# Attention over a masked graph: earlier masks, shared copies of turned tiles, and another bank for the output projection

**Profile.** One profiled execution on the slowest core, in us unless ns is written; L12 is line 12 of the kernel. 1 busy time (PEld: TensorE's weight loads), 2 busy tenths in 40 slices (PEclk: granted clock), 3 DMA queues, 4 the chain that ended last, 5 costly groups with the idle time before them and its releaser, 6 DMA issues.

```text
span 2243.8 us, 37962 instructions
## 1 busy us (share of the span) xinstructions
PE 1953.9 (87%) x9575; PEld 950.7 (42%) x9582; DVE 1656.1 (74%) x2686; ACT 1400.5 (62%) x2118; POOL 1378.1 (61%) x817
## 2 busy tenths in 40 slices
PE   4977676299999999999999999999999999999995
PEld 3543222144444444444444444444444444444442
DVE  2548996777776776777677677767767776776776
ACT  3214444376776676677667667766766776676773
POOL 0026997266766675666667566666756666665663
PEclk9979998599999999999999999999999999999997
DMA  7100000054454353445434344544435454444543
GB/s 188 38 0 0 0 0 1 9 103 84 86 102 76 75 96 74 92 82 102 77 75 93 74 94 80 102 77 77 91 74 98 77 102 79 80 89 77 98 80 70
DMA packets 635424, 166.90 MB, mean 74 GB/s; under 512 B 631920, under 2 KB 633200, under 8 KB 635376
## 3 DMA queue, kind: packets, MB, share of 16 engines
q1 hardware_dynamic: 628672, 160.90, 38.2%
q10 hardware_dynamic: 6704, 5.40, 0.8%
HBM read 13.13 MB, written 2.10 MB: 7 GB/s over the span
## 4 chain that ended last, share of the span: by engine, by line
PE 65%; issue 13%; DVE 8%; POOL 6%; SPq 4%; DMA 2%; ACT 1%; DVEq 1%; POOLq 0%; ACTq 0%
PE ps L819 17%; PE ps L849 11%; PE ps L845 10%; PE ps L830 8%; PE ps L863 5%; PE ps L879 3%; POOL adjT L1548 2%; PE ps L632 2%; DVE masked L1360 2%; DVE y_lo L1389 2%; PE ps L856 2%; POOL tmp_d L1544 2%; PE ps L870 2%; SPq L272 2%; SPq L269 1%
## 5 line engine op out<-in xcount | busy, mean ns | idle before, releaser
L1360 DVE CUSTOM_DVE_ANT_0 masked<-ps,adj_mask,cur_scale 128x1024 f32<-128x1024 f32 x576 | 736.6, 1279 | 41.4 <-PE ps L819 26.3
L1593 POOL TENSOR_TENSOR d_lo<-probs,d_hi 128x1024 f16<-128x1024 f32 x288 | 614.5, 2137 | 189.2 <-ACT d_hi L456 171.9
L1585 POOL TENSOR_SCALAR zm<-zc 128x512 f32<-128x512 f32 x144 | 276.4, 1919 | 431.9 <-issue 307.1
L1372 DVE COPY pt<-ps 128x1024 f32<-128x1024 f32 x288 | 352.5, 1224 | 255.6 <-PE ps L830 254.8
L447 ACT ACTIVATE probs<-masked,neg_max 128x1024 f32<-128x1024 f32 x288 | 329.9, 1145 | 282.4 <-DVE neg_max L1360 282.2
L447 ACT ACTIVATE probs<-masked,shift 128x1024 f32<-128x1024 f32 x288 | 328.2, 1140 | 145.1 <-PE ps L830 80.1
L819 PE MATMUL ps<-ax,y_hi 128*128 (+1 forms) x1152 | 345.6, 382 | 30.4 <-DVE neg_max L1360 28.9
L819 PE MATMUL ps<-ax,y_lo 128*128 (+1 forms) x1152 | 344.9, 381 | 0.0
L830 PE MATMUL ps<-ident,probs 128*128 128x128 f32 x2304 | 302.3, 274 | 38.9 <-DVE pt L1372 36.8
L456 ACT ACTIVATE d_hi<-probs 128x1024 f16<-128x1024 f32 x288 | 304.4, 1057 | 30.9 <-ACT probs L447 10.6
L830 PEld LDWEIGHTS ps<-ident,probs 128*128 128x128 f32 x2304 | 264.5, 141 | 114.6 <-DVE pt L1372 63.0
(11 more groups left out here) (252 smaller groups left out, 2306.3 us busy)
## 6 DMA issues: line engine op xcount, KB each, us to landing
pt_hi<-d_hi SPq DMA_TRANSPOSE x288, 3.2
pt_lo<-d_lo SPq DMA_TRANSPOSE x288, 3.3
adjT<-in_adjT ACTq DMA_DIRECT2D x8, 512.0 KB, 11.7
tmp_d<-in_adj SPq DMA_DIRECT2D x8, 512.0 KB, 3.4
x_nat<-in_x SPq DMA_DIRECT2D x8, 256.0 KB, 7.3
out<-x SPq DMA_DIRECT2D x4, 512.0 KB, 4.5
w_all<-in_WhT ACTq DMA_DIRECT2D x2, 256.0 KB, 6.1
w_out<-in_W_out ACTq DMA_DIRECT2D x2, 256.0 KB, 7.1
```

The lines of the kernel that those rows point to most:

```text
L1360: nc.vector.tensor_tensor_reduce(out=masked[:, t % 2, :], in0=ps[:, 2 * (t % 2):2 * (t % 2) + 2, :].rearrange("p a b -> p (a b)"), in1=adj ...
L1372: nc.vector.tensor_copy(pt[:, :, t % 4 * P:t % 4 * P + P], ps[:, 4:6, :].rearrange("p a (m n) -> p (a m) n", n=P)).then_inc(s("copied"), 1)
L1585: g.tensor_scalar(zm[:, cc, :], zc[:, cc, :], 0.0, -0.99, ALU.min, ALU.mult).then_inc(s("zm"), 1)
L1593: g.tensor_tensor(d_lo[:, t, :], probs[:, t, :], d_hi[:, t, :], ALU.subtract).then_inc(s("d_lo"), 1)
```

**Starting point.**

| | us |
|---|---|
| median of 3 runs (2246.75 to 2251.23) | 2247.04 |
| the profiled execution, its own time | 2245.62 |
| its span in the trace | 2243.8 |
| TensorE matmul busy (share of the span) | 1953.9 (87%) |
| VectorE busy | 1656.1 (74%) |
| ScalarE busy | 1400.5 (62%) |
| GpSimd busy | 1378.1 (61%) |

**Task.**

```python
def gat_layer(x, graph, W, b):
    h = x @ W
    s = jnp.einsum('bnd,bmd->bnm', h, h) * graph
    s = jnp.where(s == 0.0, NEG_INF, s)
    a = jax.nn.softmax(s, axis=2)
    return jnp.einsum('bnm,bmd->bnd', a, h) + b

heads = jax.vmap(lambda W, b: gat_layer(flow_x, graph, W, b))(Wh, bh)
cat = jnp.moveaxis(heads, 0, 2).reshape(B, N, H * D)
x = jax.nn.leaky_relu(cat, negative_slope=0.01)
out = gat_layer(x, graph, W_out, b_out)
```

**Change tried.** The mask of a tile is issued one step `t` earlier on VectorE (tile `t + 2` in step `t`). The copy of a turned tile is split: VectorE takes bank 4, ScalarE bank 5, each with its own semaphore, and the turn's two halves wait for them one by one. The output projection goes to bank 4, in four parts in steps 0 to 3, where no turned tile lies in that bank; with it the `late` order of the following unit goes. One part of the weighing moves from step 2 to step 1.

```diff
 # ScalarE
+            def copy(v, t):
+                act.wait_ge(s("pT"), 4 * v + t - BY_DMA + 1)
+                if t == BY_DMA:
+                    act.wait_ge(s("pv"), 8 * v + 8)
+                act.nop(nofuse=True)
+                act.activation(pt[:, T // 2:T, t % 4 * P:t % 4 * P + P], ps[:, 5, :].rearrange("p (m n) -> p m n", n=P), ACT.Copy).then_inc(s("copied_b"), 1)
...
-                    if t == 0 and late:
-                        take_proj(v - 2, 1, out_unit)
-                    if t == (1 if late else 0) and not first:
+                    if t == 0 and not first:
                         take_y(v, 1)
...
                     if t == 4:
+                        if h_batch is not None:
+                            take_h(h_batch, 0)
+                            take_h(h_batch, 1)
...
-                    if t == 6 and h_batch is not None:
-                        take_h(h_batch, 0)
-                        take_h(h_batch, 1)
-                    if t == 7 and not first and h_batch is None:
+                    if t == 7 and not first:
                         take_proj(v - 1, 1, prev_out)
                     if t < 7:
                         exp(v, t + 1)
                     elif not last:
                         exp(v + 1, 0)
+                    if t >= BY_DMA:
+                        copy(v, t)
 # TensorE
                 for m in range(T):
+                    if m == T // 2 and (started(v) or t > BY_DMA):
+                        pe.wait_ge(s("copied_b"), 4 * v + t - BY_DMA)
                     last = nc.tensor.transpose(ps[:, 4 + m // 4, m % 4 * P:m % 4 * P + P], probs[:, t % 4, m * P:m * P + P], ident[:])
...
                 if part == 0:
-                    pe.wait_ge(s("cat"), 2 * HEADS * q + 2 * HEADS + 2)
-                for h in range(HEADS // 2 * part, HEADS // 2 * part + HEADS // 2):
+                    pe.wait_ge(s("copied"), 4 * HEADS * q + 4 * HEADS + 4)
+                if part in (0, 3):
+                    pe.wait_ge(s("cat"), 2 * HEADS * q + 2 * HEADS + (2 if part == 3 else 0))
+                for h in (2 * part, 2 * part + 1):
                     for cc in range(2):
-                        last = nc.tensor.matmul(ps[cc * F:cc * F + F, 7, :], w_out[:, h, 0:F], cat[:, h, cc * HALF:cc * HALF + HALF],
+                        last = nc.tensor.matmul(ps[cc * F:cc * F + F, 4, :], w_out[:, h, 0:F], cat[:, h, cc * HALF:cc * HALF + HALF],
...
+                    if t < 4 and h_batch is not None:
+                        make_h(h_batch, t)
...
-                        for cc, part in (((0, 2), (0, 3)), ((1, 0),), ((1, 1),), ((1, 2), (1, 3)))[t]:
+                        for cc, part in (((0, 2), (0, 3)), ((1, 0), (1, 1)), (), ((1, 2), (1, 3)))[t]:
                             weigh(v - 1, cc, part, prev_out)
                     if t >= BY_DMA:
+                        if t == BY_DMA and h_batch is not None:
+                            pe.wait_ge(s("h_lo"), 2 * h_batch + 2)
                         turn(v, t)
-                    if t == 0 and late:
-                        pe.wait_ge(s("z"), 2 * (v - 1))
-                        make_y(v, 1, o)
...
-                    if t == 4 and h_batch is not None:
-                        pe.wait_ge(s("y_out"), 2 * v + 3)
-                        make_h(h_batch, 0)
-                    if t == 5 and h_batch is not None:
-                        make_h(h_batch, 1)
 # VectorE
-                nc.vector.tensor_copy(pt[:, :, t % 4 * P:t % 4 * P + P], ps[:, 4:6, :].rearrange("p a (m n) -> p (a m) n", n=P)).then_inc(s("copied"), 1)
+                nc.vector.tensor_copy(pt[:, 0:T // 2, t % 4 * P:t % 4 * P + P], ps[:, 4, :].rearrange("p (m n) -> p m n", n=P)).then_inc(s("copied"), 1)
...
                 for t in range(T):
-                    if t < 7:
-                        mask(v, t + 1)
+                    if t < 6:
+                        mask(v, t + 2)
                     elif not last:
-                        if not out_unit:
+                        if t == 6 and not out_unit:
...
-                        mask(v + 1, 0)
+                        mask(v + 1, t - 6)
-                    if t == 6 and h_batch is not None:
+                    if t == 4 and h_batch is not None:
                         take_h(h_batch, 0)
                         take_h(h_batch, 1)
...
-                    if t == (5 if h_batch is None else 6) and not first:
+                    if t == 5 and not first:
                         normalise(v - 1, 1)
```

More of the change, by code:

```diff
@@ L488, in take_h @@
                 high = ax[0:F, q, half] if isinstance(q, int) else ax[0:F, bass.ds(q, 1), half].squeeze(1)
-                act.activation(high, ps[cc * F:cc * F + F, 7, :], ACT.Copy, scale=h_inv[cc * F:cc * F + F, :]).then_inc(s("h_hi"), 1)
+                act.activation(high, ps[cc * F:cc * F + F, 4, :], ACT.Copy, scale=h_inv[cc * F:cc * F + F, :]).then_inc(s("h_hi"), 1)
             def take_back(b):
@@ L494, in take_back, with unit @@
                 act.activation(x2[:, b], ps[:, 7, :].bitcast(FP16), ACT.Copy).then_inc(s("h_x2"), 1)
-            def unit(v, first=False, last=False, out_unit=False, h_batch=None, late=False, prev_out=None, next_out=None, back=()):
+            def unit(v, first=False, last=False, out_unit=False, h_batch=None, prev_out=None, next_out=None, back=()):
                 prev_out = out_unit if prev_out is None else prev_out
@@ L503, in unit @@
                         hi(v, t)
-                    if t == 0 and late:
-                        take_proj(v - 2, 1, out_unit)
-                    if t == (1 if late else 0) and not first:
+                    if t == 0 and not first:
                         take_y(v, 1)
-                    if t == 0 and not first:
                         take_sum(v - 1, 0)
@@ L554, in _ @@
                 unit(q * HEADS + 1, h_batch=q - 1)
-                unit(q * HEADS + 2, late=True)
+                unit(q * HEADS + 2)
                 with act.Fori(3, HEADS + 1) as j:
@@ L558, in _ @@
             unit((B - 1) * HEADS + 1, h_batch=B - 2)
-            unit((B - 1) * HEADS + 2, late=True)
+            unit((B - 1) * HEADS + 2)
             with act.Fori((B - 1) * HEADS + 3, B * HEADS - 1) as v:
@@ L566, in _ @@
             unit(v0 + 1, out_unit=True, h_batch=B - 1, back=((0, 4),))
-            unit(v0 + 2, out_unit=True, late=True, back=((4, 5),))
+            unit(v0 + 2, out_unit=True, back=((4, 5),))
             unit(v0 + 3, out_unit=True, back=((0, 6), (4, 7)))
@@ L840, in weigh @@
                         pe.wait_ge(s("copied"), 4 * v + 4)
+                        pe.wait_ge(s("copied_b"), 4 * v + 4)
                         pe.wait_ge(s("xs"), v + 1)
@@ L875, in make_h, with unit @@
                 if part == 0:
-                    pe.wait_ge(s("cat"), 2 * HEADS * q + 2 * HEADS + 2)
-                for h in range(HEADS // 2 * part, HEADS // 2 * part + HEADS // 2):
+                    pe.wait_ge(s("copied"), 4 * HEADS * q + 4 * HEADS + 4)
+                if part in (0, 3):
+                    pe.wait_ge(s("cat"), 2 * HEADS * q + 2 * HEADS + (2 if part == 3 else 0))
+                for h in (2 * part, 2 * part + 1):
                     for cc in range(2):
-                        last = nc.tensor.matmul(ps[cc * F:cc * F + F, 7, :], w_out[:, h, 0:F], cat[:, h, cc * HALF:cc * HALF + HALF],
+                        last = nc.tensor.matmul(ps[cc * F:cc * F + F, 4, :], w_out[:, h, 0:F], cat[:, h, cc * HALF:cc * HALF + HALF],
                                                 start=(h == 0), stop=(h == HEADS - 1), skip_group_check=True)
-                if part == 1:
+                if part == 3:
                     last.then_inc(s("h_made"), 2)
-            def unit(v, first=False, last=False, out_unit=False, h_batch=None, late=False, prev_out=None, next_out=None, back=()):
+            def unit(v, first=False, last=False, out_unit=False, h_batch=None, prev_out=None, next_out=None, back=()):
                 o = out_unit
@@ L923, in unit @@
                             make_y(v + 1, 0, next_out)
-                    if t == 4 and h_batch is not None:
-                        pe.wait_ge(s("y_out"), 2 * v + 3)
-                        make_h(h_batch, 0)
-                    if t == 5 and h_batch is not None:
-                        make_h(h_batch, 1)
-                    if t == (5 if h_batch is None else 6) and not first:
-                        if h_batch is not None:
-                            pe.wait_ge(s("h_lo"), 2 * h_batch + 2)
-                        elif last:
+                    if t == 5 and not first:
+                        if last:
                             pe.wait_ge(s("z"), 2 * v - 1)
@@ L937, in unit @@
                         repeat_inverse(v - 1, 1)
-                    if t == (6 if h_batch is None else 7) and not first:
+                    if t == 6 and not first:
                         project(v - 1, 1, prev_out)
-                    if t == 7 and not last and h_batch is None:
```

(24 more changed lines are left out.)

**Estimate beforehand.** TensorE was taken to bound the kernel, busy 22.16 of 23.57 us in a steady unit. Savings of 27.6 + 20 + 12.2 + 20 = 80 us gave about 2165 us, range 2118 to 2222.

**Effect.** Faster: a run takes 1.7% less time than it did.

| | us |
|---|---|
| before, median of 4 runs (2246.75 to 2251.23) | 2247.76 |
| after, median of 4 runs (2208.66 to 2213.09) | 2211.4 |
| ratio, with its 95% interval | 0.9832 (0.9818 to 0.9847) |
| span of the profiled execution, before and after | 2243.8 and 2208.9 |

The kernel is faster by 36 us, where 82 were forecast. The page of the kernel after, its busy times: VectorE has given up 140 us and ScalarE has taken on 151.

What follows compares the result with a forecast made beforehand.

Steps and rivals of the forecast that it cites:

- TensorE sets the pace: In a steady unit of 23.57 us TensorE is busy 22.16, so little more than a microsecond per unit can be won.
- the wait of the scores: TensorE's scores wait for a mask that VectorE reaches late; masks issued two tiles ahead should remove all 27.6 us.
- The split copy: At the turn of tile 5, half a copy takes about half the time; some 15 of 35.5 us waiting stays.
- a tail of 0.17 us: Each TensorE stop costs some 0.17 us that the waits don't count; some 115 stops give 20 us.
- the late y: TensorE's wait for y_lo beside the output projection, 12.2 us, goes when the projection moves to bank 4.
- ScalarE's copies: Four added copies per unit on ScalarE, 0.59 us each, raise its 16.90 us to 19.3 of some 22.4, which fits.
- The way to a slower kernel: ScalarE waits for turns, delaying exps; 72 units would add 94 us, about 2340 us; chance of slower 0.10.

**Why the forecast had the direction right and more than twice the gain.**

**The main cause.** The change won 36 us because the steady unit fell from 23.57 to 22.68 us, and no more than that because a new stall took back what the moved projection should have won. In each of 8 units TensorE stood still for 3.1 to 3.3 us ahead of the turn of tile 4 (25.8 us in all, a wait that the kernel before hasn't got). VectorE had to read the projection out of bank 4 first, and in its program these reads stood behind the mask of tile 6, whose scores TensorE makes only just before that turn. With the reads moved ahead of the mask, and nothing else changed, the kernel took 2181.12 us, 30 us less than the changed kernel, and the units with the projection fell from 32.5 us to 29.4. The gain of the steady unit needs both the earlier masks and the shared copy: with the masks put back alone the unit takes 23.86 us, with the whole copy back on VectorE 23.36.

Point by point:

- *TensorE sets the pace and little more than a microsecond per steady unit can be won.* Right: it won 0.89 of 23.57 us.
- *Masks two ahead take away the wait of the scores, 27.6 us.* Right: 1.7 us of idle time is left ahead of those matmuls.
- *The split copy leaves some 15 us of the 35.5 us wait at the turn, because ScalarE's half comes behind an exp.* The size was off: 22.4 us are left, so 13.1 went and not 20. In the timeline of the kernel after, ScalarE's half does come behind an exp (started at 1005.46, the copy at 1006.60) and is done 0.05 us after VectorE's. But the turn needs it only for its second half, and what starts the turn is VectorE's half, which stands behind the mask that now goes first. The same reordering that removed one wait keeps part of the other.
- *Each stop costs a tail of 0.17 us, and some 115 stops go, for 20 us.* Mis-sized: two stops per unit were counted as gone, and one of the two only became shorter, which saves no tail. About 10 us.
- *The projection in bank 4 removes the late y and its 12.2 us.* That wait did go. The step that failed is that the forecast put no new wait in its place. The move makes the turn of tile 4 wait for the bank's readers, and the forecast didn't ask where these readers stand in VectorE's program after the masks were moved. The wait of 25.8 us is twice what was removed.
- *ScalarE's copies, 2.4 us a unit, still fit.* Right: ScalarE is busy for 19.03 of 22.68 us, and the sum of its busy time rose by 151 us with no harm. With the whole copy back on VectorE the kernel took 2259.47 us, 48 us more.
- *The way to a slower kernel: ScalarE, in order, stands waiting for each turn before its copy and comes late with its exps.* The first half of it happened without harm. In the changed kernel ScalarE waits 161.8 us for turns before its copies, 156 times and up to 3.7 us, and from 500 to 2220 us no wait for an exp is among TensorE's listed waits. With the masks one tile ahead the steady unit is slower than before, 23.86 us, but not in this way, since ScalarE's copies there wait 0.9 us in all.

```profile
ACT pt L464 <- PE ps L839: 161.8, 156, 3.7
```

With the sizes as measured the forecast's sum is 27.6 + 13.1 + 12.2 + 10 - 25.8 = 37 us. That this meets the 36 measured is partly luck, since smaller things, such as a lower granted clock behind four of the eight stalls (some 1.4 us each time in the early units), are not in it.

A steady unit takes, by the traces:

| us | masks one ahead | masks two ahead |
|---|---|---|
| whole copy on VectorE | 23.57 | 23.36 |
| copy shared with ScalarE | 23.86 | 22.68 |

The left upper field is the kernel before. The other three also have one part of the weighing moved by a step, which was not tried by itself, and the projection in bank 4, which no steady unit contains. So the right column and the lower row each compare one change: with the masks two ahead the shared copy is worth 0.68 us, and with the shared copy the earlier masks are worth 1.18. Together that is twice the 0.89 that was won, so the parts do not simply add up, or the moved weighing costs a steady unit something by itself; the runs don't separate the two. With whole copies the early mask pushes a 1.22 us copy behind it, and the turn of tile 5 waits 0.93 us. With late masks the trace points to the moved weighing: VectorE then waits 161.9 us instead of 51.7 before it normalises, with a mask behind that wait, and TensorE stops up to 0.6 us for ScalarE's output `zc`. That this makes the 23.86 is not shown. The forecast put the moved weighing at nothing, and its terms hold for the whole change only: nothing in them says that with either of the two parts taken back at most 0.2 us of the gain is left.

The account of the two traces closes: 46 steady units at 0.9 us and nine others, -43.3 us; the eight pairs of a unit with the projection and the unit behind it, +4.1; beginning and end, +4.4; together -34.9, the difference of the spans. With the reads moved ahead the pairs were 31 us shorter.

**What to carry to other kernels.**

When one instruction is moved forward in an in-order program, everything that stays behind it inherits its wait: list what stands directly behind the moved instruction, and for each ask whether another engine waits for it. Moving a buffer to a new bank moves the wait, too; the next writer of the bank waits for the readers at the place where these stand, so on their own engines the readers belong ahead of anything that waits for later work of the writer's engine. And parts of one change that reorder the same engine should be priced together, since here taking one of two parts back lost 0.68 or 1.18 us a unit where both had won 0.89. That goes for the small edits too: the one part of the weighing that moved was neither priced nor tried alone.

**What the runs showed of the hardware.**

**The stall costs more than its length.** In four of the eight units of the kernel after, TensorE's granted clock fell to half in the stall or up to 1.3 us behind its end. Here it fell at about 1823.5 us, in busy times by short stretches of the kernel after; the column PEclk is the granted clock, 0.50 being the level of 1.2 GHz:

```profile
core 0: us, PE busy (x) PEld busy (x) DVE busy (x) ACT busy (x) POOL busy (x), PEclk, DMA share, GB/s
1822.00:1824.00 2.00, 0.00 (x0) 0.00 (x0) 1.94 (x4) 1.11 (x2) 1.07 (x1) 0.88 0.00 0
1824.00:1826.00 2.00, 1.41 (x7) 1.41 (x8) 0.53 (x1) 0.00 (x0) 0.00 (x0) 0.50 0.00 0
1826.00:1828.00 2.00, 2.00 (x7) 0.97 (x6) 1.29 (x2) 1.32 (x2) 0.00 (x0) 0.50 0.00 0
1828.00:1830.00 2.00, 2.00 (x11) 1.94 (x10) 1.29 (x2) 0.40 (x2) 0.00 (x0) 0.50 0.00 0
1830.00:1832.00 2.00, 2.00 (x11) 1.17 (x10) 1.71 (x4) 1.72 (x3) 0.00 (x0) 0.91 0.04 8
```

The turn of eight blocks behind that stall took 1.97 us instead of the 1.04 to 1.09 at the full clock:

```profile
1824.59 1.97 PE L839 MATMUL ps<-ident,probs 128*128 128x128 f32 x8 [3.09 <-DVE ax L1401]
```

Early pairs with such a fall took 56.4 us, pairs with the same stall and no fall 55.0, so one such fall cost about 1.4 us. With the reads moved ahead no stall was left there; the granted clock was 1.00 in a stretch of 18 us around the turn in each of the eight units, and all but the last two pairs were within 0.01 us of one another. The Trainium skill, "TensorE: Matmul & The Clock Gate", Part 1, says that the throttled level is the default and that activity releases it. The trace agrees in part: the level fell in or just behind an idle stretch and came back 3 to 6 us after work resumed. With the whole copy back on VectorE the same stalls (25.7 us in eight) brought the fall in all eight units, a mean granted clock of 0.91 over 18 us each. No run here shows why in the kernel after four of the eight stalls brought it and four didn't.

**Two readers of PSUM in different banks did not slow each other.** When the two half copies started 0.01 us apart in the kernel after, they took what they take one after the other (0.60 and 0.69 us at 1011.41 and 1012.02):

```profile
1011.41 0.60 ACT L464 ACTIVATE pt<-ps 128x512 f32<-128x512 f32 x1 [1.13 <-PE ps L839]
1012.02 0.69 DVE L1377 COPY pt<-ps 128x512 f32<-128x512 f32 x1
...
1014.87 0.60 ACT L464 ACTIVATE pt<-ps 128x512 f32<-128x512 f32 x1 [0.66 <-PE ps L839]
1014.88 0.69 DVE L1377 COPY pt<-ps 128x512 f32<-128x512 f32 x1 [0.18 <-PE ps L839]
```

The Trainium skill, "PSUM — Partial Sum Buffer", Specifications (TRN2), says that ScalarE and VectorE read PSUM in parallel at full bandwidth as long as they are in different banks, and these rows agree. Half of the copy cost VectorE 0.69 of 1.22 us, more than half.
